# A transformer layer on eight cores: squares on ScalarE, a third score buffer in attention, two PSUM halves for the gate

**Profile.** One profiled execution on the slowest core, in us unless ns is written; L12 is line 12 of the kernel. 1 busy time (PEld: TensorE's weight loads), 2 busy tenths in 40 slices (PEclk: granted clock), 3 DMA queues, 4 the chain that ended last, 5 costly groups with the idle time before them and its releaser, 6 DMA issues.

```text
span 5283.6 us, 58759 instructions; the slowest of 8 cores (5272.1 to 5283.6 us)
## 1 busy us (share of the span) xinstructions
PE 4496.2 (85%) x22576; PEld 1864.5 (35%) x22576; DVE 822.0 (16%) x1407; ACT 1020.1 (19%) x1780; POOL 76.3 (1%) x137
## 2 busy tenths in 40 slices
PE   2599999999894687888999549999998329999999
PEld 0144444444881121221222104444443014444444
DVE  4700000000001221111111350000100750000000
ACT  0000000000113566666676300000000000000000
POOL 0000000000000000000000000000000000000000
PEclk7799999999997999999999759999999659999999
DMA  7222222222224101001000133444445603434443
GB/s 116 46 59 53 57 60 58 59 51 60 48 42 131 55 17 37 22 12 43 9 10 10 44 94 96 111 109 112 111 112 122 121 1 104 111 105 112 107 113 98
DMA packets 176607, 374.68 MB, mean 71 GB/s; under 512 B 32272, under 2 KB 65040, under 8 KB 161680
## 3 DMA queue, kind: packets, MB, share of 16 engines
q0 software_dynamic: 33280, 152.12, 16.3%
q1 hardware_dynamic: 143056, 218.81, 12.7%
HBM read 413.53 MB, written 109.31 MB: 99 GB/s over the span
## 4 chain that ended last, share of the span: by engine, by line
PE 73%; DMA 14%; DVE 5%; issue 3%; ACT 2%; DVEq 2%; SPq 0%; ACTq 0%; POOLq 0%
PE psB L586 14%; PE psA L586 13%; PE psA L367 10%; PE psB L367 10%; PE psD L496 7%; PE psC L470 5%; PE psB L504 4%; PE psA L504 4%; DMA x1scr<-fa 3%; DMA fa<-xt 3%; DMA arena<-ascr 2%; PE psC L403 2%; ACT arena L476 2%; DVEq L117 2%; PE psD L403 2%
## 5 line engine op out<-in xcount | busy, mean ns | idle before, releaser
L586 PE MATMUL psB<-arena 128*128 128x512 bf16 x4096 | 901.4, 380 | 20.3 <-DVE fa L611 20.2
L586 PE MATMUL psA<-arena 128*128 128x512 bf16 x4096 | 897.9, 380 | 0.0
L476 ACT ACTIVATE arena<-psC 128x512 bf16<-128x512 f32 x1280 | 749.1, 596 | 281.8 <-PE psC L470 270.1
L470 PE MATMUL psC<-arena 128*128 128x512 bf16 x1280 | 469.9, 384 | 225.8 <-ACT arena L476 146.6
L484 DVE TENSOR_TENSOR arena<-arena 128x512 bf16<-128x512 bf16 x512 | 217.8, 425 | 2509.4 <-ACT arena L476 2507.1
L586 PEld LDWEIGHTS psB<-arena 128*128 128x128 bf16 x4096 | 397.6, 98 | 516.7 <-issue 49.0
L367 PE MATMUL psB<-arena 128*128 128x512 bf16 x2560 | 567.9, 382 | 8.7 <-DVE arena L331 8.7
L586 PEld LDWEIGHTS psA<-arena 128*128 128x128 bf16 x4096 | 398.6, 98 | 491.7 <-issue 17.7
L367 PE MATMUL psA<-arena 128*128 128x512 bf16 x2560 | 562.4, 381 | 0.0
L496 PE MATMUL psD<-arena,onc 128*1 128x512 bf16 x1280 | 486.1, 380 | 23.2 <-DVE arena L484 13.3
L367 PEld LDWEIGHTS psB<-arena 128*128 128x128 bf16 x2560 | 249.5, 98 | 320.1 <-issue 22.6
(11 more groups left out here) (66 smaller groups left out, 1519.1 us busy)
## 6 DMA issues: line engine op xcount, KB each, us to landing
arena<-w POOLq DMA_DIRECT2D x112, 1024.0 KB, 8.3
fa<-xt SPq DMA_DIRECT2D x128, 256.0 KB
x1scr<-fa SPq DMA_DIRECT2D x128, 256.0 KB
fa<-x1scr SPq DMA_DIRECT2D x128, 256.0 KB
out<-fa SPq DMA_DIRECT2D x128, 256.0 KB
arena<-xt POOLq DMA_DIRECT2D x8, 2048.0 KB, 15.0
qscr<-arena SPq DMA_DIRECT2D x64, 256.0 KB
arena<-qscr SPq DMA_DIRECT2D x16, 1024.0 KB
```

The costliest lines, as they stand in the source:

```text
L470: e.matmul(p, l, r, start=True, stop=True, skip_group_check=True),
L476: e.activation(o, i, AF.Exp, bias=np.float32(SHIFT), scale=np.float32(SC)),
L586: e.matmul(p[:, hh * 512:(hh + 1) * 512], l, r, start=s, stop=t, skip_group_check=True),
```

**Old kernel.**

| what | value |
|---|---|
| time, median of 3 runs | 5286.0 us (5282.7 to 5509.29) |
| time of the profiled execution | 5285.19 us |
| its span, slowest core | 5283.6 us (the others from 5272.1) |
| busy: PE, DVE, ACT | 4496.2, 822.0, 1020.1 us |
| exponentials, L476 | 1280, 749.1 us busy, 596 ns each |
| PE idle before the score matmuls, L470 | 225.8 us, of it 146.6 ended by ACT L476 |
| copies at a head's end, L516 and L528 | 128 of 576 ns, 128 of 578 and 579 ns |
| squares, L255 | 128 on DVE, median 692 ns |
| PE idle before the gate's transposition, L660 | 64.3 us for 10 of them, ended by DVE |

**Reference program.**

```python
def layer(x):                       # x: (8, 2048, 4096) float32
    x = x + attn(layernorm(x))      # 32 query heads, 8 key/value heads of 128, causal
    x = x + ffn(layernorm(x))
    return x

def attn(q):
    qkv = q @ w_qkv.T               # w_qkv: (6144, 4096)
    scores = einsum('bskgd,btkd->bkgst', qh, kh) / sqrt(128)
    probs = softmax(where(causal, scores, finfo.min))
    return einsum('bkgst,btkd->bskgd', probs, vh) @ w_dense.T

def ffn(x):
    logits = x @ gate_w.T + expert_bias              # 4 experts
    one_hot = one_hot(argmax(logits))
    z = einsum('nh,erh->ner', x, lora_A)             # rank 8
    delta = einsum('neh,ne->nh', einsum('ner,ehr->neh', z, lora_B), one_hot)
    return x @ W_up.T + delta
```

**Modification.** The squares of both layernorms go from VectorE (`tensor_mul`) to ScalarE (`square`). The scores of attention rotate through three PSUM buffers, the two halves of `psC` and the second half of `psD`, where they had two. The gate's logits alternate between the two halves of `psC` (the bias matmul, the maximum, the comparison and the masking follow the same half).

```diff
@@ layernorm
-                    P.emit("vector",
-                           lambda e, o=sq_ap, i=x_ap: e.tensor_mul(o, i, i),
+                    P.emit("scalar",
+                           lambda e, o=sq_ap, i=x_ap: e.square(o, i),
                            reads=AH(col, col + ST), writes=(stgB[c % 2],))
@@ attention
+                    qk_rot = [(psC[:, 0:512], psCh[0]),
+                              (psC[:, 512:1024], psCh[1]),
+                              (psD[:, 512:1024], psDh[1])]
+
                     def qk_step(tc):
...
-                        qk_ap = psC[:, (tc % 2) * 512:(tc % 2 + 1) * 512]
+                        qk_ap, qk_buf = qk_rot[tc % 3]
...
-                               writes=(psCh[tc % 2],))
+                               writes=(qk_buf,))
...
-                               reads=(psCh[tc % 2],),
+                               reads=(qk_buf,),
@@ gate
         for ssg in range(16):
             scol = ssg * 128
+            zo = (ssg % 2) * 512
+            zb = psCh[ssg % 2]
...
-                       e.matmul(psC[:, 0:36], l, r, start=s, stop=False,
+                       e.matmul(psC[:, z:z + 36], l, r, start=s, stop=False,
                                 skip_group_check=True),
                        reads=AH(col, col + 128) + [gaB],
-                       writes=(psCh[0],))
+                       writes=(zb,))
```

More of the change, by code:

```diff
@@ L636, in build @@
                 P.emit("tensor",
-                       lambda e, l=lhs, r=rhs, s=(c == 0):
-                       e.matmul(psC[:, 0:36], l, r, start=s, stop=False,
+                       lambda e, l=lhs, r=rhs, s=(c == 0), z=zo:
+                       e.matmul(psC[:, z:z + 36], l, r, start=s, stop=False,
                                 skip_group_check=True),
                        reads=AH(col, col + 128) + [gaB],
-                       writes=(psCh[0],))
+                       writes=(zb,))
             P.emit("tensor",
-                   lambda e: e.matmul(psC[:, 0:4], onr[:, :], bias_sb[:, :],
+                   lambda e, z=zo: e.matmul(psC[:, z:z + 4], onr[:, :], bias_sb[:, :],
                                       start=False, stop=True, skip_group_check=True),
-                   reads=(biasB, onrB), writes=(psCh[0],))
+                   reads=(biasB, onrB), writes=(zb,))
             P.emit("vector",
-                   lambda e: e.reduce_max(mx[:, :], psC[:, 0:4], axis=AX.X),
-                   reads=(psCh[0],), writes=(mxB,))
+                   lambda e, z=zo: e.reduce_max(mx[:, :], psC[:, z:z + 4], axis=AX.X),
+                   reads=(zb,), writes=(mxB,))
             P.emit("vector",
-                   lambda e: e.tensor_scalar(oh[:, :], psC[:, 0:4], mx[:, 0:1],
+                   lambda e, z=zo: e.tensor_scalar(oh[:, :], psC[:, z:z + 4], mx[:, 0:1],
                                              None, ALU.is_ge),
-                   reads=(psCh[0], mxB), writes=(ohB,))
+                   reads=(zb, mxB), writes=(ohB,))
             for ee in range(4):
                 P.emit("vector",
-                       lambda e, v=ee: e.tensor_scalar(zm[:, v * 8:(v + 1) * 8],
-                                                       psC[:, 4 + v * 8:4 + (v + 1) * 8],
+                       lambda e, v=ee, z=zo: e.tensor_scalar(zm[:, v * 8:(v + 1) * 8],
+                                                       psC[:, z + 4 + v * 8:z + 4 + (v + 1) * 8],
                                                        oh[:, v:v + 1], None, ALU.mult),
-                       reads=(psCh[0], ohB), writes=(zmB,))
+                       reads=(zb, ohB), writes=(zmB,))
             P.emit("tensor",
```

**Forecast.** VectorE was taken to set the end in layernorm, TensorE to bound attention, and the transposition's wait for VectorE to hold the gate. 5286 - 40 (layernorms) - 25 (attention) = 5221 us, range 5188 to 5262 us.

**Outcome.** The edit saved 1.5% of the run time.

The changed kernel takes 0.9847 of the time before (95% interval 0.9832 to 0.9861), which of 5286 us is 81 us. Its median is 5217.34 us (5199.5 to 5791.93, 9 runs). The comparison leaves disturbed executions out, so it isn't the ratio of the medians. In the profiled execution the slowest core spans 5200.8 us.

| stretch of core 5 | before, us | after, us | difference |
|---|---|---|---|
| start to the first score matmul (first layernorm, Q, K, V) | 1650.5 | 1619.3 | -31.2 |
| first to last score matmul (attention) | 1319.6 | 1291.0 | -28.6 |
| to the gate's first matmul (division, dense, second layernorm) | 1278.2 | 1248.0 | -30.2 |
| the gate's first to last logits matmul | 98.2 | 97.8 | -0.4 |
| from there to the end | 937.1 | 938.3 | +1.2 |

The account below looks back on a forecast made before the run.

Parts of the forecast that it names:

- Layernorm, forecast 40 us: Both layernorms: second half's squares on ScalarE save about 22 us each, first half's cost about 2 us; 40 us saved.
- what stays exposed: Layernorm's second half: the last transfer's tail of squares and sums stays exposed, some 2 to 5 us.
- The loss in the first half: Layernorm's first half: squares stay exposed, mostly waiting for transfers, and the slower ScalarE costs about 2 us.
- That the squares fit beside the application: Layernorm: 32 squares at 1.01 us on ScalarE take 33 us, within VectorE's about 44 us of applying first-half factors.
- Attention, forecast 25 us: Head starts: third buffer lets one more score matmul into the 1.08 us stall; 96 heads by 0.26 us, 25 us saved.
- Gate, forecast nothing: Gate: a group's transposition waits for VectorE ahead of the next group on TensorE, so psC's second half brings nothing.
- The way to the other side: Attention: exponential's wait moves to the sum's matmul, costing 0.1 us in each of 1280 steps; 128 us, result 5349 us.

**Why the prediction was right.**

The main cause: half of the squares of each layernorm, those of the second 1024 tokens, stood on VectorE between its application of the first half's factors and the second half's row operations (which make the factors from the sums), on the path that sets the end. On ScalarE they run beside the application. The distance from one half's row operations to the next half's fell from 89.4 to 62.6 us in the first layernorm and from 89.9 to 63.2 us in the second (core 5). With only these squares moved the kernel took 0.9875 of the time before (0.9823 to 0.9927); with only the first half's moved, as many squares, 0.9983 (0.9959 to 1.0006). The second cause is the third score buffer in attention, 30 us: with it alone the kernel took 0.9921 (0.9883 to 0.9959).

- *Layernorm, forecast 40 us: 22 us gained in each of the two by the second half's squares, and 2 us lost in each by the first half's.* The mechanism held; one term of the gain was mis-sized. It is what stays exposed: 2 to 5 us were taken off each layernorm for the squares and sums behind the last transfer, and the traces show 0.03 to 1.17 us of waiting ahead of the row operations, 0.23 us on average over cores and layernorms. So a layernorm gained 26 to 27 us and not 22. In the first layernorm 1.3 of them come from something that the forecast didn't have, a table load of ScalarE that left the way from the row operations to the application of factors. The loss in the first half was right in size: with ScalarE the row operations of the first layernorm come 9.8 us after the start of the last eight squares, with VectorE 7.9 us, so 1.9 us later. In the second layernorm, counted from the end of the dense stage, they come after 28.95 us with the full change, 27.72 us with the first half's squares alone and 27.26 us before, a loss of 0.5 to 1.7 us. Together some 50 us in place of 40.
- *That the squares fit beside the application* was true, but with less room than forecast: 33 us were expected for 32 squares beside 44 us of application, from the price of a copy out of PSUM of the same size, 1.01 us. A square took 1.05 us, most pairs of them 2.31 us with the wait for the sums, and with the waits for transfers all 32 took 43.5 us beside 45.0 us (core 5). They ended 0.6 us before the application did. That so little stayed exposed is in part luck: with only the second half's squares moved, one core's last transfer came later, and 3.10 us stood exposed in its second layernorm.
- *Attention, forecast 25 us.* It was said that one more score matmul fits into the stall of TensorE at the start of each head but those of four key tiles, for 0.22 us as a bare matmul or 0.30 us by the distance to the sum's matmul, and the mean of the two was taken. The heads of 8, 12 and 16 tiles lost 0.31, 0.32 and 0.31 us, those of 4 none. The distance in the trace was the right price. Beside the score matmul's 0.22 us it holds 0.08 us, and the weight load of the sum's matmul, which no longer follows a score matmul there, takes as long (0.079 us). 96 heads by 0.31 are 30 us. That a third buffer given to the third key tile of a head alone gained the same (14.77 us for a head of 16 tiles, as with the full rotation, and 15.07 before) shows that it is the head's start and nothing along the head. That it is this weight load which makes up the 0.08 us was argued, not tried.
- *Gate, forecast nothing.* With the gate's part alone the kernel took 0.9998 (0.9985 to 1.0010). The reason given, that the transposition of a group stands on TensorE ahead of the next group's matmuls and waits for VectorE, was tried by moving it behind them: a group then took 1.88 us in place of 3.63, and the gate 26 us less. That the new order alone, without the second half, would bring next to nothing is an estimate and was not tried. The Trainium skill, "PSUM — Partial Sum Buffer", section "Engine vs sequencer instructions", says that matmuls start and complete in program order; the trace agrees. With the gate's part alone the next group's matmuls never passed a transposition, which waited 2.2 us for VectorE in each group but the first, while the other half of `psC` lay free.
- *The way to the other side*, that a wait ahead of the sum's matmul costs 0.1 us in each of 1280 steps, didn't come about. In the middle of a head of 16 tiles one step takes 0.845 us before (sum's matmuls at 2402.49, 2403.33, 2404.18 us) and after (2378.17, 2379.01, 2379.86 us).

The sum: 50 us and 30 us make 80 us, and 81 us were measured. 65 us had been forecast; of the gap some 10 us are the layernorms, most of it the exposed tails that weren't there, and 5 us the price of the score matmul.

One rule of thumb would have argued against the change: the Trainium skill, "ScalarE: Activation LUTs", section "Rules for kernel authors", advises VectorE for `mul` because it is faster per element. The trace agrees on the direction, 0.69 us for a square on VectorE against 1.05 us on ScalarE, and the kernel is still faster, since in that stretch everything waited for VectorE and ScalarE was idle.

**What to carry to other kernels.**

Moving work to an idle engine pays for what it takes off the stretch that sets the end, even if the instruction costs more there, as long as the idle engine is done in time. For the same instructions elsewhere it pays nothing: look for the place where the busy engine has other work to do meanwhile. A further buffer gained here only what the in-order engine could reach before its next blocked instruction. Price it by the distance between starts in the trace, and look whether one instruction that waits stands ahead of the work that the buffer was to free.

**What the runs showed of the hardware.**

Two matmuls with one column of weights each, one into partition 0 and one into partition 32 of the same bank, ran side by side. The timeline of TensorE before, core 5:

```profile
165.83 0.38 PE L267 MATMUL psC<-arena,onc 128*1 128x512 bf16 x1 [0.26 <-DVE arena L255]
165.83 0.38 PE L260 MATMUL psC<-arena,onc 128*1 128x512 bf16 x1
166.04 0.38 PE L267 MATMUL psC<-arena,onc 128*1 128x512 bf16 x1
166.04 0.38 PE L260 MATMUL psC<-arena,onc 128*1 128x512 bf16 x1
```

The pair starts in the same 10 ns and the next pair 0.21 us later, so the four sums of a chunk cost the time of two. VectorE waited only 0.16 us for every second of them.

In the stretch in which the sums now follow ScalarE's pace (107 to 151 us, core 5) the granted clock is 0.66, a mixture of the levels 1.2 and 2.4 GHz; before, in the stretch of the same sums (158 to 182.5 us), it was 0.94. From 107.2 to 116.3 us, where TensorE came out of a time with a handful of matmuls, it is 0.50: the two pairs of a chunk start 0.38 us apart, and two squares take 2.31 us with ScalarE's wait for the sums. From 116.4 to 124.8 us it is 0.99: the pairs start 0.21 us apart, and two squares take 2.14 us. So the lower level cost 0.17 us for every two squares. It didn't show in the second half, where VectorE set the end; in the first half, where the squares are exposed, up to 0.7 us of the last eight squares' 9.8 us can be its price, by an estimate of four pairs at 0.17 us.

The table load of ScalarE took 1.28 us each time. With squares on ScalarE from the start, the first layernorm had one, ahead of the first square, and none ahead of its square roots.
